# Two edits in a six-section layer program: the exponent inputs of a WKV scan, and the pass that adds an expert layer's sum to its input

## The chip, the cores and the metric

The program runs on the 8 cores of one Trainium2 chip. Each core takes one of the eight batch elements (2048 tokens of 1024 channels) through the whole network. The cores exchange nothing. Time is the device time of the slowest core in microseconds (us).

## What is computed

Two "macaron" layers: half a feed-forward step, an attention step, half a feed-forward step again. Layer 0 has an RWKV feed-forward net and a WKV scan. Layer 1 has a mixture of experts and a linear attention with a 3-tap convolution.

```
x = x + 0.5 * L0_ffn(layernorm(x))       # RWKV channel mix
x = x + L0_attn(layernorm(x))            # time mix, with the WKV scan
x = x + 0.5 * L0_ffn(layernorm(x))
x = x + 0.5 * L1_ffn(layernorm(x))       # shared expert + top-2 of 8 experts, each 1536 wide
x = x + L1_attn(layernorm(x))            # linear attention + 3-tap convolution
x = x + 0.5 * L1_ffn(layernorm(x))
```

The part of the WKV step that the first edit touches, where p is the running maximum:

```
q  = maximum(p, u + k_t)
e1 = exp(p - q)
e2 = exp(u + k_t - q)
y  = (e1 * a + e2 * v_t) / (e1 * b + e2)
```

## The kernel before, in words

**Order.** The host program is recorded as one list of operations (`Prog`). Every operation names its engine and the byte ranges that it reads and writes. `build` walks the list in its order, puts each operation into its engine's queue and places semaphore waits ahead of it wherever ranges overlap. So each engine works in the order of the list. DMAs are issued from two queues: SP (`SYNC`) and POOL (`GP`); the second can cast and accumulate. A DMA also belongs to a named stream (`xin`, `xout`, `acc`, `wt`, `xbf`, ...), and inside a stream a DMA is issued only when the one before it has landed. All of SBUF is one tensor, `arena`, from which the sections carve their tiles with `alloc`, `mark` and `release`. Two sections that use the same bytes wait for each other, and two that don't may overlap. Activations cross from section to section through DRAM (xA to xE).

**`emit_l0attn`** (L0 attention) works in 8 blocks of 256 tokens. `stage1(b + 1)` makes layer norm, the three mixes and the projections k, v and r. Then comes `stage2(b)`, which is the scan, and `stage3(b)`, the output projection. In `stage2`, for channel groups h = 0 to 7: a scan for p into `s_P` (L584), the exponent inputs T1 and T2 as two halves of `s_T12` (L598, L603), one Exp over both (L606), and scans for a and b (L612, L618). Then the second pair of exponent inputs is built on VectorE. L625 makes u + k in eight pieces, L630 makes the maximum q in `s_Q`, L633 and L636 subtract q. After them comes the Exp of L639 and the division (L641 to L663).

**`emit_l1ffn`** (the experts; tag m1 the first time, m2 the second) has nine expert passes, e = 0 for the shared one, each over 4 blocks of 512 tokens. Per block there are 12 pairs of gate and up products (L1285, L1293), activations, and 8 down products (L1319). Each is copied to SBUF by ScalarE (L1327) and added into a DRAM sum `l1f_acc` with an accumulating DMA of 256 KB (L1329, POOL, stream `acc`). After the last expert `finalize(b, b * TB)` runs for the four blocks. It makes x_out = x_in + 0.5 * acc in chunks of two channel groups, four chunks to a block, over two pairs of small buffers. Per chunk SP issues the load of x (L1487), the load of acc (L1490), and after VectorE's multiply-add (L1495) the store (L1498). Both loads are in one stream. Chunk 0 of block 0 reads, by its declared range, what the first down product of the *last* block writes, so the first four chunks run between the last block's accumulations.

**What follows.** After m1 comes `emit_l1attn`. It first issues on POOL the weight loads `l1a_wqT` and `l1a_wkT` (L291), then the load of xD's first block (L870), and VectorE clears three borders (L835, L836, L837). Its layer norm begins with sums on PE (L1057), two copies on ScalarE (L1062, L1065) and subtractions on VectorE (L1069). In bytes of the arena, the finalize buffers lie at 171200 to 187584, behind the second pair of expert weights, and the attention's weight tiles at 159104 to 191872. After m2 nothing follows: its last store ends the program.

Of the kernel before, what the change touches and what calls it, by code (L numbers as in the profile page):

```python
# [7 lines left out]
F32 = mybir.dt.float32  # L8
BF16 = mybir.dt.bfloat16
U8 = mybir.dt.uint8  # L10
AF = mybir.ActivationFunctionType
ALU = mybir.AluOpType
AX = mybir.AxisListType

B, T, C = 8, 2048, 1024
# [9 lines left out]
CH = 8  # L25
# [3 lines left out]
def dram_reg(ap, t0=0, t1=1 << 30):  # L29
    return (ap.tensor.name, 0, 128, t0 * 4, t1 * 4)  # L30
# [464 lines left out]
def emit_l0attn(P, A, nc, x_in, x_out, wk_bf, wv_bf, wr_bf, wo_bf, tm_sb,  # L495
# [80 lines left out]
    def stage2(b):  # L576
# [47 lines left out]
        for h in range(CH):  # L624
            P.dve(lambda nc, h=h: nc.vector.tensor_scalar(  # L625
                s_T12.ap[:, h, TB:2 * TB], kb.ap[:, h, :], tf_sb.ap[:, h:h + 1], None,
                op0=ALU.add),
                [kb.r(b0=h * TB * 2, b1=(h + 1) * TB * 2), tf_sb.r()],
                [s_T12.r(b0=(h * 2 + 1) * TB * 4, b1=(h + 1) * 2 * TB * 4)])
        P.dve(lambda nc, psh=psh, T2=T2: nc.vector.tensor_tensor(  # L630
            s_Q.ap, psh, T2, op=ALU.max),
            [s_P.r(), s_T12.r()], [s_Q.r()])
        P.dve(lambda nc, T2=T2: nc.vector.tensor_tensor(  # L633
            T2, T2, s_Q.ap, op=ALU.subtract),
            [s_T12.r(), s_Q.r()], [s_T12.r()])
        P.dve(lambda nc, psh=psh, T1=T1: nc.vector.tensor_tensor(  # L636
            T1, psh, s_Q.ap, op=ALU.subtract),
            [s_P.r(), s_Q.r()], [s_T12.r()])
        P.act(lambda nc: nc.scalar.activation(s_F12.ap, s_T12.ap, AF.Exp),  # L639
# [572 lines left out]
def emit_l1ffn(P, A, nc, x_in, x_out, consts, psum, psum_bfs, acc_d, y_d, tag):  # L1212
# [49 lines left out]

    def expert_body(e, finalize=None):
        par = e % 2
        wg, wu = s_wg[par], s_wu[par]
        for b in range(NB):
# [48 lines left out]
            for dg in range(4):  # L1315
                for (di, pd) in ((0, psum[4]), (1, psum[7])):
                    dh = dg * 2 + di
                    for hk in range(HK):
# [14 lines left out]
                        [(acc_d.tensor.name, 0, 128, (dh * T + t0) * 4, (dh * T + t0 + TB) * 4)])  # L1333
            if finalize is not None:
                finalize(b, t0)

# [142 lines left out]
    s_wu[1] = A.alloc(f"{tag}_wu1", [128, CH, HALF], BF16)  # L1479
    s_xf = [A.alloc(f"{tag}_xf{i}", [128, 2, TB], F32) for i in range(2)]  # L1480
    s_af = [A.alloc(f"{tag}_af{i}", [128, 2, TB], F32) for i in range(2)]

    def finalize(b, t0):
        for c in range(4):
            dh = c * 2
            xf, af = s_xf[c % 2], s_af[c % 2]
            P.dma('SYNC', 'xin', lambda nc, t0=t0, dh=dh, xf=xf: nc.sync.dma_start(  # L1487
                out=xf.ap, in_=xin_v[:, dh:dh + 2, t0:t0 + TB]),
                [dram_reg(x_in, t0, t0 + TB)], [xf.r()])
            P.dma('SYNC', 'xin', lambda nc, t0=t0, dh=dh, af=af: nc.sync.dma_start(  # L1490
                out=af.ap, in_=acc_v[:, dh:dh + 2, t0:t0 + TB]),
                [(acc_d.tensor.name, 0, 128, (dh * T + t0) * 4,
                  ((dh + 1) * T + t0 + TB) * 4)],
                [af.r()])
            P.dve(lambda nc, xf=xf, af=af: nc.vector.scalar_tensor_tensor(  # L1495
                xf.ap, af.ap, 0.5, xf.ap, op0=ALU.mult, op1=ALU.add),
                [af.r(), xf.r()], [xf.r()])
            P.dma('SYNC', 'xout', lambda nc, t0=t0, dh=dh, xf=xf: nc.sync.dma_start(  # L1498
                out=xout_v[:, dh:dh + 2, t0:t0 + TB], in_=xf.ap),
                [xf.r()], [dram_reg(x_out, t0, t0 + TB)])  # L1500

    load_gu(1, 1)
    for e in range(1, 9):
        if e + 1 < 9:
            load_gu(e + 1, (e + 1) % 2)
        expert_body(e)
        if e + 1 < 9:
            load_wd(e + 1)
    for b in range(NB):
        finalize(b, b * TB)  # L1510
    A.release()
    A.release()
# [258 lines left out]
```

How the kernel before makes its waits and increments, by code:

```python
    def build(self):  # L107
# [60 lines left out]
            if op['stream'] is not None and dma_index[i] > 0:  # L168
                key = ('s', op['stream'])
                v = 16 * dma_index[i]
                if (key not in waits) or waits[key][1] < v:
                    waits[key] = (ssem[op['stream']], v)
            for key, (sem, val) in sorted(waits.items()):
                hk = (e, key)
                if hiwater.get(hk, 0) >= val:
                    continue
                hiwater[hk] = val
                eo.wait_ge(sem, val)
            inst = op['fn'](nc)
            if op['stream'] is not None:
                inst.then_inc(ssem[op['stream']], 16)
            elif i in inc_no:
                inst.then_inc(esem[e], 1)
        for s, cnt in stream_pos.items():
            nc.sync.wait_ge(ssem[s], 16 * cnt)
        return self
```

## Time and profile before

| what | value |
|---|---|
| times of the runs shown | 9126.37 and 8643.79 us, median 8885.08 |
| the profiled execution | 8655.11 us; span of its slowest core (core 1) 8654.1 us |
| spans of all cores | 8596.2 to 8654.1 us |
| mean granted TensorE clock by core | 0.851 to 0.855 |
| busy: PE, DVE, ACT, POOL | 68%, 24%, 18%, 6% of the span |

The span runs from the core's first to its last instruction. Times inside it are counted from its start, on core 1. L numbers are lines of the kernel above. The two executions timed lie far apart, and their median is only the mean of the two. The profiled execution agrees with the lower one.

### The profile page before, as it was taken

The numbers are of one execution on the slowest core, as the hardware profiler recorded it, in microseconds if no ns is written. First come the engines' busy times: TensorE is split into PE (matmuls) and PEld (weight loads), VectorE is DVE, ScalarE is ACT, GpSimd is POOL, SyncE is SP. The second block draws the span as 40 slices with busy tenths as digits, with TensorE's granted clock in tenths as the row PEclk, the third lists the DMA queues.
The fourth block names the chain that finished last, engine by engine and source line by source line (L and its number), as shares of the span: only waits on it lengthen the run. The fifth ranks groups of instructions, "written<-read, shape, count | busy, mean of one in ns | idle before, by whom it ended". The sixth has DMA issues, their size and how long they took to land.

```text
span 8654.1 us, 76030 instructions; the slowest of 8 cores (8596.2 to 8654.1 us)
## 1 busy us (share of the span) xinstructions
PE 5895.6 (68%) x26720; PEld 2644.0 (31%) x26720; DVE 2084.5 (24%) x3666; ACT 1563.7 (18%) x2635; POOL 553.6 (6%) x671
## 2 busy tenths in 40 slices
PE   4533335457878888778893345667889888887892
PEld 1222222123333333333331112223333333333331
DVE  2455564310111111111111352110111111111111
ACT  1122222122111111111110222022111111111110
POOL 0000000000011001000010000000001000011010
PEclk9766667778999999999996776888999999999996
DMA  4310022323453454355234203423454454255234
GB/s 78 78 30 20 20 49 68 71 66 73 74 87 51 78 81 69 59 85 82 44 58 119 49 15 86 97 63 71 79 80 64 68 83 78 46 86 86 45 57 125
DMA packets 344836, 588.15 MB, mean 68 GB/s; under 512 B 18808, under 2 KB 145784, under 8 KB 344464
## 3 DMA queue, kind: packets, MB, share of 16 engines
q0 software_dynamic: 182704, 373.37, 28.9%
q1 hardware_dynamic: 161760, 209.91, 7.9%
q8 instruction: 222, 3.64, 0.2%
q14 instruction: 150, 1.23, 0.1%
HBM read 595.84 MB, written 209.72 MB: 93 GB/s over the span
## 4 chain that ended last, share of the span: by engine, by line
PE 49%; DMA 29%; DVE 9%; ACT 6%; issue 5%; another core or an unknown queue 1%; DVEq 0%; ACTq 0%; SPq 0%; POOLq 0%; POOL 0%
DMA l1f_acc<-arena 20%; PE pb L1285 17%; PE pb L1293 17%; PE pb L1319 3%; PE pb L397 3%; PE pb L564 2%; PE pb L1030 2%; PE pb L418 1%; DMA arena<-xC 1%; DMA arena<-l1f_acc 1%; DVE arena L551 1%; PE pb L673 1%; ACT arena L1073 1%; PE pb L1076 1%
## 5 line engine op out<-in xcount | busy, mean ns | idle before, releaser
L1319 PE MATMUL pb<-arena 128*128 128x512 bf16 x6912 | 1583.4, 387 | 548.2 <-ACT arena L1327 547.6
L1285 PE MATMUL pb<-arena 128*128 128x512 bf16 x6912 | 1664.8, 384 | 112.7 <-ACT arena L1302 75.6
L1293 PE MATMUL pb<-arena 128*128 128x512 bf16 x6912 | 1651.9, 382 | 40.6 <-DMA arena<-l1f_wu 40.6
L1305 DVE TENSOR_TENSOR arena<-pb,arena 128x512 bf16<-128x512 f32 x768 | 530.8, 691 | 3928.4 <-PE pb L1293 2337.4
L1319 PEld LDWEIGHTS pb<-arena 128*128 128x128 bf16 x6912 | 673.6, 99 | 1446.0 <-issue 704.2
L1285 PEld LDWEIGHTS pb<-arena 128*128 128x128 bf16 x6912 | 671.9, 99 | 959.8 <-issue 186.7
L1293 PEld LDWEIGHTS pb<-arena 128*128 128x128 bf16 x6912 | 682.4, 99 | 878.5 <-issue 79.5
L1302 ACT ACTIVATE arena<-pb 128x512 bf16<-128x512 f32 x864 | 517.4, 599 | 2122.1 <-PE pb L1285 2122.1
L1329 POOL DMA_DIRECT2D l1f_acc<-arena x576 | 469.4, 815 | 5031.3 <-ACT arena L1327 2940.2
L1327 ACT COPY arena<-pb 128x512 f32<-128x512 f32 x576 | 337.7, 586 | 2257.4 <-DMA l1f_acc<-arena 1552.9
L1311 DVE TENSOR_TENSOR arena<-arena 128x512 bf16<-128x512 bf16 x864 | 367.5, 425 | 528.1 <-PE pb L1285 324.6
L397 PE MATMUL pb<-arena 128*128 128x512 bf16 x1024 | 259.4, 410 | 145.9 <-DVE arena L383 145.9
L1057 PE MATMUL pb<-arena 128*128 128x512 bf16 x160 | 47.7, 451 | 403.4 <-DMA arena<-xD 188.9
L564 PE MATMUL pb<-arena 128*128 128x256 bf16 x1536 | 204.1, 294 | 146.6 <-DVE arena L551 138.3
L673 PE MATMUL pb<-arena 128*128 128x256 bf16 x512 | 74.0, 319 | 328.7 <-DVE arena L663 328.7
L1076 PE MATMUL pb<-arena 128*128 128x512 bf16 x160 | 71.4, 626 | 253.0 <-ACT arena L1073 253.0
L564 PEld LDWEIGHTS pb<-arena 128*128 128x128 bf16 x1536 | 159.0, 104 | 193.3 <-issue 167.4
L1030 PE MATMUL pb<-arena 128*128 128x512 bf16 x768 | 181.6, 393 | 45.8 <-DMA arena<-l1a_wlep 45.8
L397 PEld LDWEIGHTS pb<-arena 128*128 128x128 bf16 x1024 | 104.0, 102 | 304.6 <-issue 201.5
L844 PE MATMUL pb<-arena 128*128 128x512 bf16 x512 | 128.1, 398 | 84.3 <-ACT arena L851 56.1
L673 PEld LDWEIGHTS pb<-arena 128*128 128x128 bf16 x512 | 56.9, 114 | 345.8 <-issue 330.8
L1057 PEld LDWEIGHTS pb<-arena 128*128 128x128 bf16 x160 | 17.8, 113 | 430.5 <-issue 418.8
(177 smaller groups left out, 2658.3 us busy)
## 6 DMA issues: line engine op xcount, KB each, us to landing
l1f_acc<-arena POOLq DMA_DIRECT2D x576, 256.0 KB, 4.1
arena<-l1f_yd SPq DMA_DIRECT2D x72, 1024.0 KB
arena<-l1f_wd POOLq DMA_DIRECT2D x16, 3072.0 KB, 24.1
arena<-l1f_wg POOLq DMA_DIRECT2D x16, 3072.0 KB, 44.0
arena<-l1f_wu POOLq DMA_DIRECT2D x16, 3072.0 KB, 62.8
arena<-l1f_acc SPq DMA_DIRECT2D x32, 512.0 KB
arena<-x_in SPq DMA_DIRECT2D x4, 2048.0 KB
xA<-arena SPq DMA_DIRECT2D x4, 2048.0 KB, 9.4
```

What stands on the lines that cost most here:

```text
L397: P.pe(lambda nc, h=h, dh=dh, pb=pb, wbf=wbf, src=src: nc.tensor.matmul(pb.ap, wbf.ap[:, h, dh * 128:(dh + 1) * 128], src.ap[:, h, :], sta ...
L564: P.pe(lambda nc, h=h, dh=dh, pb=pb, wbf=wbf, src=src: nc.tensor.matmul(pb.ap[:, 0:TB], wbf.ap[:, h, dh * 128:(dh + 1) * 128], src.ap[:, h ...
L673: P.pe(lambda nc, h=h, dh=dh, pb=pb: nc.tensor.matmul(pb.ap[:, 0:TB], wo_bf.ap[:, h, dh * 128:(dh + 1) * 128], s_sy.ap[:, h, :], start=(h ...
L1030: P.pe(lambda nc, dt=dt, h=h, dh=dh, t0=t0, pb=pb: nc.tensor.matmul(pb.ap, wlep_bf.ap[:, dt * CH + h, dh * 128:(dh + 1) * 128], s_y.ap[:, ...
L1285: P.pe(lambda nc, h=h, mt=mt, pg=pg, wg=wg, ys=ys: nc.tensor.matmul(pg.ap, wg.ap[:, h, mt * 128:(mt + 1) * 128], ys.ap[:, h, :], start=(h ...
L1293: P.pe(lambda nc, h=h, mt=mt, pu=pu, wu=wu, ys=ys: nc.tensor.matmul(pu.ap, wu.ap[:, h, mt * 128:(mt + 1) * 128], ys.ap[:, h, :], start=(h ...
L1302: P.act(lambda nc, pg=pg, sg=sg: nc.scalar.activation(sg.ap, pg.ap, AF.Silu), [pg.r()], [sg.r()])
L1305: P.dve(lambda nc, pu=pu, su=su, cr=cr: nc.vector.tensor_tensor(su.ap, pu.ap, cr.ap, op=ALU.mult), [pu.r(), cr.r()], [su.r()])
L1311: P.dve(lambda nc, mt=mt, sg=sg, su=su: nc.vector.tensor_tensor(s_h.ap[:, mt, :], sg.ap, su.ap, op=ALU.mult), [sg.r(), su.r()], [s_h.r(b0= ...
L1319: P.pe(lambda nc, hk=hk, dh=dh, pd=pd: nc.tensor.matmul(pd.ap, s_wd.ap[:, hk, dh * 128:(dh + 1) * 128], s_h.ap[:, hk, :], start=(hk == 0), ...
L1327: P.act(lambda nc, pd=pd, ab=ab: nc.scalar.copy(ab.ap, pd.ap), [pd.r()], [ab.r()])
L1329: P.dma('GP', 'acc', lambda nc, e=e, dh=dh, t0=t0, ab=ab: nc.gpsimd.dma_start(out=acc_v[:, dh, t0:t0 + TB], in_=ab.ap, accum_op=(ALU.bypas ...
```

## The change

**Edit 1**, in `stage2`: u + k (L625) is made by ScalarE with a per-channel bias. q is not formed any more. VectorE makes the difference D = p - (u + k) once into `s_Q` (L630), and then T2 = min(-D, 0) (L633) and T1 = min(D, 0) (L636) with one tensor operand each. These are the same numbers as u + k - q and p - q.

**Edit 2**, in `emit_l1ffn`: `finalize` with its two pairs of buffers of two channel groups goes. Behind the expert loop the arena is released, and one pair of buffers of all eight groups (`s_xf`, `s_af`, 16 KB each per partition) is placed at its freed bytes, 122048 to 154816. Four rounds load x, load acc, multiply-add and store, 2 MB each. The declared range of the acc load is now the whole sum. The parameter `finalize` of `expert_body`, which nothing passed, is dropped too.

```diff
         for h in range(CH):
-            P.dve(lambda nc, h=h: nc.vector.tensor_scalar(
-                s_T12.ap[:, h, TB:2 * TB], kb.ap[:, h, :], tf_sb.ap[:, h:h + 1], None,
-                op0=ALU.add),
+            P.act(lambda nc, h=h: nc.scalar.activation(
+                s_T12.ap[:, h, TB:2 * TB], kb.ap[:, h, :], AF.Identity,
+                bias=tf_sb.ap[:, h:h + 1]),
...
         P.dve(lambda nc, psh=psh, T2=T2: nc.vector.tensor_tensor(
-            s_Q.ap, psh, T2, op=ALU.max),
+            s_Q.ap, psh, T2, op=ALU.subtract),
             [s_P.r(), s_T12.r()], [s_Q.r()])
-        P.dve(lambda nc, T2=T2: nc.vector.tensor_tensor(
-            T2, T2, s_Q.ap, op=ALU.subtract),
-            [s_T12.r(), s_Q.r()], [s_T12.r()])
-        P.dve(lambda nc, psh=psh, T1=T1: nc.vector.tensor_tensor(
-            T1, psh, s_Q.ap, op=ALU.subtract),
-            [s_P.r(), s_Q.r()], [s_T12.r()])
+        P.dve(lambda nc, T2=T2: nc.vector.tensor_scalar(
+            T2, s_Q.ap, -1.0, 0.0, op0=ALU.mult, op1=ALU.min),
+            [s_Q.r()], [s_T12.r()])
+        P.dve(lambda nc, T1=T1: nc.vector.tensor_scalar(
+            T1, s_Q.ap, 0.0, None, op0=ALU.min),
+            [s_Q.r()], [s_T12.r()])
...
-    s_xf = [A.alloc(f"{tag}_xf{i}", [128, 2, TB], F32) for i in range(2)]
-    s_af = [A.alloc(f"{tag}_af{i}", [128, 2, TB], F32) for i in range(2)]
-
-    def finalize(b, t0):
-        for c in range(4):
-            dh = c * 2
-            xf, af = s_xf[c % 2], s_af[c % 2]
...
+
+    A.release()
+    s_xf = A.alloc(f"{tag}_xf", [128, CH, TB], F32)
+    s_af = A.alloc(f"{tag}_af", [128, CH, TB], F32)
     for b in range(NB):
-        finalize(b, b * TB)
-    A.release()
+        t0 = b * TB
+        P.dma('SYNC', 'xin', lambda nc, t0=t0: nc.sync.dma_start(
+            out=s_xf.ap, in_=xin_v[:, :, t0:t0 + TB]),
+            [dram_reg(x_in, t0, t0 + TB)], [s_xf.r()])
+        P.dma('SYNC', 'xin', lambda nc, t0=t0: nc.sync.dma_start(
+            out=s_af.ap, in_=acc_v[:, :, t0:t0 + TB]),
+            [(acc_d.tensor.name, 0, 128, 0, 1 << 40)], [s_af.r()])
+        P.dve(lambda nc: nc.vector.scalar_tensor_tensor(
+            s_xf.ap, s_af.ap, 0.5, s_xf.ap, op0=ALU.mult, op1=ALU.add),
+            [s_af.r(), s_xf.r()], [s_xf.r()])
+        P.dma('SYNC', 'xout', lambda nc, t0=t0: nc.sync.dma_start(
+            out=xout_v[:, :, t0:t0 + TB], in_=s_xf.ap),
+            [s_xf.r()], [dram_reg(x_out, t0, t0 + TB)])
     A.release()
```

How the queues change. First VectorE in one block of `stage2`, between the scans and the division (`arena` is any tile in SBUF):

```order
 L618 SCALAR_TENSOR_TENSOR arena<-arena 128x256
-L625 TENSOR_SCALAR arena<-arena 128x256 x8
 L630 TENSOR_TENSOR arena<-arena 128x2048
-L633 TENSOR_TENSOR arena<-arena 128x8x256
-L636 TENSOR_TENSOR arena<-arena 128x8x256
+L633 TENSOR_SCALAR arena<-arena 128x8x256
+L636 TENSOR_SCALAR arena<-arena 128x8x256
 L641 TENSOR_TENSOR arena<-arena 128x2048
```

The eight small instructions leave VectorE, and two of the large ones take one tensor instead of two. The eight stand on ScalarE between its two Exps:

```order
 L606 ACTIVATE arena<-arena 128x4096
+L625 ACTIVATE arena<-arena 128x256 x8
 L639 ACTIVATE arena<-arena 128x4096
```

L630 on VectorE now waits for the eighth of them. Next SP behind m1's last expert. Before, this group of three stands there sixteen times, over two channel groups:

```order
L1487 DMA arena<-xC 128x2x512
L1490 DMA arena<-l1f_acc 128x2x512
L1498 DMA xD<-arena 128x2x512
```

After, a group of three stands there four times, over eight channel groups (the line numbers shift by a few):

```order
L1491 DMA arena<-xC 128x8x512
L1494 DMA arena<-l1f_acc 128x8x512
L1500 DMA xD<-arena 128x8x512
```

The order within a group stays. Each x load behind the first now waits for the store ahead of it, because both use the one buffer. Last POOL at the border from m1 to the attention, with the semaphores that each row waits for, before:

```order
L1329 DMA l1f_acc<-arena 128x512 [waits sem_ACT,sem_acc] x32
L291 DMA arena<-l1a_wqT 128x8x1024 [waits sem_DVE,sem_wt,sem_xout]
L291 DMA arena<-l1a_wkT 128x8x1024 [waits sem_wt,sem_xin]
L870 DMA arena<-xD 128x8x512 [waits sem_PE,sem_wtu,sem_xbf]
```

And after:

```order
L1329 DMA l1f_acc<-arena 128x512 [waits sem_ACT,sem_acc] x32
L291 DMA arena<-l1a_wqT 128x8x1024 [waits sem_wt]
L291 DMA arena<-l1a_wkT 128x8x1024 [waits sem_wt]
L870 DMA arena<-xD 128x8x512 [waits sem_PE,sem_wtu,sem_xbf,sem_xout]
```

The order is the same, but the two weight loads no longer wait for the finalize's stores and loads, since its buffers don't lie under their tiles any more. The load of xD's first block waits for the first store.

## Rows read from the trace of the kernel before

**Rows 1.** The page's chain that ended last, by engine (shares of the span)

```profile
PE 49%; DMA 29%; DVE 9%; ACT 6%; issue 5%; another core or an unknown queue 1%; DVEq 0%; ACTq 0%; SPq 0%; POOLq 0%; POOL 0%
```

**Rows 2.** Chain of waits, one block of stage2: start us, us on the chain, what

```profile
790.86 2.09 DVE arena L625 x8
793.04 2.30 DVE arena L630
```

**Rows 3.** Timeline, all engines, ScalarE in that block: start us, us, instruction, idle before

```profile
775.43 3.62 ACT L606 ACTIVATE arena<-arena 128x4096 bf16<-128x4096 f32 x1
...
800.22 3.62 ACT L639 ACTIVATE arena<-arena 128x4096 bf16<-128x4096 f32 x1 [21.18 <-DVE arena L636]
```

**Rows 4.** Single lines: duration ns min/median/max, first and last start us, forms

```profile
L854 DVE TENSOR_SCALAR arena<-arena x64: 426/427/428, 4851.2 to 5109.6; 128x512 f32<-128x512 f32 x64
L851 ACT ACTIVATE arena<-pb,arena x64: 687/688/690, 4850.4 to 5108.8; 128x512 f32<-128x512 f32 x64
L379 DVE TENSOR_TENSOR arena<-arena x8: 4425/4425/4426, 90.9 to 1601.3; 128x4096 f32<-128x4096 bf16 x8
```

**Rows 5.** Groups of instructions by form, 2090 to 2180 us and 430 to 1330 us: busy us, mean ns

```profile
L1420 DVE TENSOR_SCALAR arena<-arena 128x128 f32<-128x128 f32 x1 | 0.2, 227 | 0.1
...
L719 ACT ACTIVATE arena<-arena 128x256 f32<-128x256 f32 x8 | 3.3, 417 | 16.6 <-DVE arena L715 16.6
L719 ACT ACT_TABLE_LOAD x1 | 1.3, 1283 | 2.4 <-DVE arena L715 2.4
```

**Rows 6.** Chain of waits, end of m1 and start of the attention: start us, us, what

```profile
4605.48 4.32 DMA l1f_acc<-arena
...
4610.31 5.85 DMA l1f_acc<-arena
...
4765.92 4.52 DMA arena<-xC
4770.51 3.74 DMA arena<-l1f_acc
...
4779.31 18.60 DMA arena<-l1a_wqT
...
4799.44 22.39 DMA arena<-xD
```

**Rows 7.** Timeline of POOL and of DVE there: start us, us, instruction, idle before

```profile
4648.39 0.84 POOL L1329 DMA_DIRECT2D l1f_acc<-arena  x1 [6.29 <-DMA l1f_acc<-arena]
4779.31 0.93 POOL L291 DMA_DIRECT2D arena<-l1a_wqT  x1 [130.08 <-DMA xD<-arena]
...
4774.34 1.23 DVE L1495 SCALAR_TENSOR_TENSOR arena<-arena 128x1024 f32<-128x1024 f32 x1 [9.01 <-DMA arena<-l1f_acc]
4775.96 1.76 DVE L836 MEMSET arena<- 128x2048 bf16 x1 [0.38 <-DVE arena L835]
4827.00 4.14 DVE L1069 TENSOR_TENSOR arena<-arena 128x512 bf16<-128x512 bf16 x8 [49.25 <-ACT arena L1065]
```

**Rows 8.** Chain of waits, 2 MB transfers with no weight load beside them, in the attention

```profile
5390.92 6.56 DMA xE<-arena
5397.55 7.71 DMA arena<-xD
```

**Rows 9.** DMA issues, 405 to 432 us: KB each, median us to landing

```profile
arena<-l0a_WrT POOLq DMA_DIRECT2D x1, 2048.0 KB, 21.0
xA<-arena SPq DMA_DIRECT2D x1, 2048.0 KB, 21.2
```

**Rows 10.** DMA issues, 4560 to 4860 us, and landing times of the four loads of L870

```profile
xD<-arena SPq DMA_DIRECT2D x16, 512.0 KB, 3.0
...
DMA to landing us min/median/max: 8.4/8.7/22.4
```

**Rows 11.** Chain of waits, last block of m2: start us, us, what

```profile
8474.13 4.63 DMA l1f_acc<-arena
...
8479.27 5.36 DMA l1f_acc<-arena
```

More of the change, by code:

```diff
@@ L1261, in load_wd, with expert_body @@
                 [reg(wd_d.name)], [s_wd.r()])
-    def expert_body(e, finalize=None):
+    def expert_body(e):
         par = e % 2
@@ L1333, in expert_body @@
                         [(acc_d.tensor.name, 0, 128, (dh * T + t0) * 4, (dh * T + t0 + TB) * 4)])
-            if finalize is not None:
-                finalize(b, t0)
     load_gu(0, 0)
@@ L1479, in emit_l1ffn @@
     s_wu[1] = A.alloc(f"{tag}_wu1", [128, CH, HALF], BF16)
-    s_xf = [A.alloc(f"{tag}_xf{i}", [128, 2, TB], F32) for i in range(2)]
-    s_af = [A.alloc(f"{tag}_af{i}", [128, 2, TB], F32) for i in range(2)]
-    def finalize(b, t0):
-        for c in range(4):
-            dh = c * 2
-            xf, af = s_xf[c % 2], s_af[c % 2]
[L1487 to L1500, printed above, removed]
     load_gu(1, 1)
```

## The prediction, made before the changed kernel ran

> **What bounds the kernel now.** I read the chain of waits first, by engine: PE holds 49% of it and DMA 29% [rows 1]. So the program is no one-engine case, and an edit pays only where the chain passes through it. I then looked at three places in the chain and at the engines' timelines around them.
>
> In a block of the L0 attention the chain goes through VectorE without a gap from the scans to the second Exp: L625 begins at 790.86, L630 at 793.04, and the Exp of L639 at 800.22 [rows 2, 3]. ScalarE has nothing to do meanwhile. Its first Exp ends at 779.05 and it sits idle for 21.18 us before L639 [rows 3]. PE waits for the division behind that. So all that VectorE saves there is saved on the path, eight times.
>
> At the end of m1 the chain is a ladder of transfers. It takes eight accumulations one after the other, from 4605.48, then chunk after chunk of the finalize. One chunk takes x and then acc, at 4.52 and 3.74 us [rows 6], then 1.23 us on VectorE [rows 7]. After the last chunk the weight load wqT is issued at 4779.31, and POOL had been idle for 130.08 us before it, waiting for the stores [rows 6, 7]. The second weight load and xD's first block follow from 4799.44, and VectorE's first subtraction of the attention's layer norm begins at 4827.00 after 49.25 us of idleness [rows 6, 7]. At the end of m2 the same ladder runs, from 8474.13 [rows 11], and nothing follows; the span ends at 8654.1.
>
> **The change, edit 1.** Leaving the path: L625, 793.04 - 790.86 = 2.18 us. The three wide instructions take 800.22 - 793.04 = 7.18 us, so 2.39 each, of which 2.30 is on the chain and 0.09 is handover [rows 2, 3]. L630 keeps that. The other two become instructions with one tensor operand. The trace has no such one of 2048 elements in float32, but it has 512 elements at 427 ns (one operation) and 128 at 227 ns (L1420, which has two operations, as the new L633) [rows 4, 5]. The slope is 200 / 384 = 0.52 ns an element, so 2048 cost 427 + 1536 x 0.52 = 1227 ns, with handover 1.32 us. Bounds: 2.39 each (nothing gained, if this shape ran as the old one) and half of 1.32. I take 1.32, since L854 is the same operation. The gain is 2.18 + 2 x (2.39 - 1.32) = 4.3 us a block, in 8 blocks 34.6 us (bounds 17 to 45).
>
> The eight pieces on ScalarE cost 417 ns (same width, float32 to float32) up to 688 ns (twice the width, with a bias like theirs) [rows 4, 5], together 3.3 to 5.5 us. They begin behind the Exp that ends at 779.05 and end by 784.6. L630, which now waits for them, comes up at 790.86. That is 6 us of cover from the scans, and they cost nothing. Behind them on ScalarE is only L639, which waits for VectorE anyway. Without the cover they would cost those 3.3 to 5.5 us a block. A table load costs 1.283 us [rows 5]; if this bias form forced one back to Exp, it could stand on the path, at most 8 x 1.28 = 10 us. L851 and the Exps around it run in the attention as 64 instructions with no table load in their row, so I count none [rows 4].
>
> **Edit 2, the end of m1.** Four terms.
>
> (a) The accumulations. The first interval, with no chunk beside it, is 4610.31 - 4605.48 = 4.83 us; over all seven it is (4648.39 - 4605.48) / 7 = 6.1, because the chunks of the first block run in between [rows 6, 7]. Now no load but x's first, long landed, runs there. So the eighth is issued at 4605.48 + 7 x 4.83 = 4639.3 (not 4648.39) and lands 4.3 later, at 4643.6. If the chunks were not the cause, 9 us of gain go.
>
> (b) The ladder. With nothing beside it a 2 MB load took 7.71 us and a 2 MB store 6.56 [rows 8]. The multiply-add over 4096 elements is 4.43 us, the price of L379 [rows 4]. A handover is 0.1. Round 0: 7.71 + 4.43 + 0.2 = 12.3. Each further round is store, x, acc, multiply-add, nothing overlapping: 6.56 + 7.71 + 7.71 + 4.43 + 0.4 = 26.8. VectorE would be done with the last round at 4643.6 + 12.3 + 3 x 26.8 = 4736.3. Bounds for one transfer: these, and four times a chunk's, 18.1 for x, 15.0 for acc [rows 6] and 12.0 for the store [rows 10]. I take the 2 MB rows, as the same size and queue; the other end is a rival below.
>
> (c) What now runs beside it. The two weight loads and xD's first block no longer wait for buffers. wqT goes out behind the eighth accumulation, at about 4640.2. This is the cover that edit 2 creates, and it is not free. A 2 MB store that ran beside such a load took 21.2 us, and the load 21.0 [rows 9], against 6.56 and 18.60 apart [rows 6, 8]: the transfer of SP lands when the weight load does. So acc's first load lands at 4640.2 + 21 = 4661.2 and not 4651.4 (+9.8). The first store, issued at 4665.8, lands with wkT at 4682.8 and not 4672.4 (+10.4). The second x load shares with xD's first block, alone 8.7 us [rows 10], for which I take +6. Together +26, and VectorE is done at 4762. Bounds: 0, and the loads' own time, 18.6 + 18.6 + 8.7 = 46.
>
> (d) The start of the attention. By 4762 all three loads have long landed, and PE and ScalarE have done L1057 to L1065. VectorE first clears its borders (1.76 us [rows 7], with the two small ones and handovers 2.3) and begins L1069 at 4764.6, not 4827.00. Gain 62 us (bounds 42 to 88). The tile of k lies under the finalize buffers, but its first write comes a whole q block later, when the last store has landed.
>
> **Edit 2, the end of m2.** There are no later loads here. The eighth accumulation is issued at 8474.13 + 5.14 (the first interval [rows 11]) + 6 x 4.83 = 8508.3 and lands at 8512.6. Round 0 takes 12.3, three rounds 80.4, the last store 6.7: the end is 8612.0, not 8654.1. Gain 42 us (bounds 25 to 50).
>
> The Trainium skill ("DMA: Bandwidth & Descriptors", section Bandwidth) wants at least 1 MiB in a transfer, and its fit for one from the POOL queue is 2.0 us plus bytes / 436e3 per us. That makes 6.8 us of 2 MB, an estimate by that page; over 14 loads and 7 stores on the path the sum would come out 11 us lower, at 8505. The rows above, 7.71 and 6.56, are from SP's queue, and I stay with them.
>
> **The sum.** 34.6 + 62 + 42 = 139 us. The profiled execution took 8655.1 (span 8654.1), so 8516. Against the median of the runs shown, 8885.08, that is not to be held: it is the mean of two runs 480 us apart, and the forecast is for an execution like the profiled one.
>
> **The rivals.**
>
> *Slower: large transfers without a second buffer.* Before, the store of a chunk and VectorE's work lay beside the next x load. Now every step waits for the one before. If what 8 cores can pull at once is the limit, a 2 MB transfer costs four chunks: +10.4 us for each of the 6 x loads on the path, +7.3 for each of the 8 acc loads and +5.4 for each of the 7 stores, 159 us together. That gives 8516 + 159 = 8675, slower by 20 us. It decides from 139 / 21 = 6.6 us more per transfer. For it: during the finalize all cores are in the same stage. Against it: [rows 8] come from a stage in which the cores work alike, too. The Trainium skill ("Trainium Kernel Development and Optimization", section Best Practices) has the rule to double-buffer so that DMA and compute overlap; by that rule alone the time would go this rival's way. What the rows give for the lost cover here is 4.43 + 6.56 a round, and it is in my sum.
>
> *The loads disturb nothing.* (c) is 0: 8490. For it: 4.43 us a round and each landing leave the DMA engines free. Against it: [rows 9].
>
> *The attention's start doesn't move as said.* The loads finish only behind the finalize, for a wait or a queue that I did not see. Then VectorE is done at 4736, the last store has landed at 4743, and what was 4827.00 - 4779.31 = 48 us still follows, so L1069 begins at 4791 and the gain is 36 instead of 62: 8542. Against it are POOL's waits in the order.
>
> *Edit 1 gives half.* One-tensor instructions at 2.39 us: 8533.
>
> **How the numbers follow.** The forecast, 8516, within 20 us: 0.66. Large transfers slow, up to slower: 0.10 (in part only, around 8590, mostly). No disturbance: 0.10. The start not moved: 0.07. Half of edit 1: 0.07. About what a measurement of this kernel can tell from no change is 2%, here 173 us. 139 us is under it. Only the upper bounds of two terms together pass it: faster 0.14. Slower by over 2% needs more than the slow rival gives: 0.03. Within 2%: 0.83. The range reaches from both good bounds, 8470, to the middle of the slow rival, 8585.
>
> **What would show it.** Right: L633 and L636 at about 1.23 us; eight activations behind L606, ended before the scans do; no new table load; L639 some 4.3 us earlier after the scans; acc intervals of 4.8 us; wqT issued within 2 us of the eighth accumulation; loads of 7 to 8 us in the rounds of m2, and slow ones (15 to 21 us) in m1's first round and a half; about 105 us from the last accumulation's issue to the end of m2. Wrong: L633 or L636 at 2.29; 2 MB loads over 12 us in m2; L1069 waiting for POOL's loads instead of VectorE's own work; a longer time in the expert passes, which nothing here touches.

## The result, and the profile after

The changed kernel's executions stand to those of the kernel before at 0.9876, with a 95% interval of 0.9856 to 0.9895, so it is 1.2% faster: some 107 us, and the same by the bound of 2%. The profiled execution took 8550.24 us, with a span of 8549.2 us on its slowest core, against 8655.1 and 8654.1 before. The medians over all executions are 8915.33 us after and 8932.59 before; many executions of every kernel here are disturbed, with one die at a lower clock, so these medians say nothing of a difference this small, and where a profile shows such a die I read the cores of the other. 8915.33 lies outside the range that was forecast, 8550.24 inside it. The forecast was a gain of 139 us and 105 to 112 came. The rest of this document is about the missing 30.

| stretch, mean of the 8 cores, us | before | after | difference | forecast |
|---|---|---|---|---|
| start to the last block's L379 (all of stage 2 in it) | 1601.0 | 1554.6 | -46.4 | -34.6 |
| of it: first L606 to last L639 | 750.24 | 709.65 | -40.6 | -34.6 |
| from there to m1's last block (dense layer, experts) | 2986.4 | 2985.3 | -1.1 | 0 |
| m1, first to eighth accumulation of the last block | 43.3 | 32.2 | -11.1 | -9 |
| m1, eighth accumulation to the attention's L1069 | 176.3 | 138.4 | -37.9 | -53 |
| attention | 724.9 | 725.9 | +1.0 | 0 |
| m2 up to its last block | 2911.9 | 2922.5 | +10.6 | 0 |
| m2, first to eighth accumulation | 43.4 | 32.2 | -11.2 | -9 |
| m2, eighth accumulation to the end | 137.3 | 121.6 | -15.7 | -33 |

The eight main rows (the second row is a part of the first and not counted) add up to -111.8, which is the difference of the cores' mean spans. 5.5 of the first row's 46.4 us fall ahead of the first L606, and no edit touches that part. They lie between the fourth L379 and the first L606: this piece took 206.6 us before and 201.6 after, and 202.9 to 207.3 in late_weights, small_clear, acc_src and acc_rows, with the same code there. The rows of the expert passes differ by as much as 30 us on one core with no edit in them: on core 1, the slowest, m1's fell by 14.6 and m2's rose by 30.4. Over the profiles of this study in which nothing of the expert passes was edited, the means (of eight cores, in e1_only of four) run from 2750 to 2766 us for m1's and from 2912 to 2939 for m2's. So the span of one execution cannot settle 10 us, and I read the stretches by themselves.

The page after, its first line and its chain by engine, answers to [rows 1]:

```profile
span 8549.2 us, 75816 instructions; the slowest of 8 cores (8482.9 to 8549.2 us)
...
PE 50%; DMA 29%; DVE 9%; ACT 6%; issue 5%; another core or an unknown queue 1%; DVEq 0%; ACTq 0%; POOLq 0%; SPq 0%; POOL 0%
```

The shares have hardly moved. A change of 1.2% doesn't show at this height, and DMA still holds 29% of the chain.

The chain of waits after, in a block of the L0 attention, answers to [rows 2] (start us, us on the chain, what):

```profile
780.42 0.64 DVE arena L618
781.06 2.19 DVE arena L630
...
783.35 1.24 DVE arena L633
...
784.68 1.24 DVE arena L636
...
786.01 3.62 ACT arena L639
```

The timeline of ScalarE in the same block answers to [rows 3] (start us, us, instruction, and the idle time before it in brackets):

```profile
765.63 3.62 ACT L606 ACTIVATE arena<-arena 128x4096 bf16<-128x4096 f32 x1
769.34 3.30 ACT L625 ACTIVATE arena<-arena 128x256 f32<-128x256 bf16 x8
786.01 3.62 ACT L639 ACTIVATE arena<-arena 128x4096 bf16<-128x4096 f32 x1 [13.36 <-DVE arena L636]
```

L630 now follows the last scan at once, and L633 and L636 take 1.24 us of the chain each instead of 2.30. The eight pieces of L625 stand on ScalarE, take 3.30 us, and are over at 772.64, which is 8.4 us before L630 wants them. No table load stands between them and the Exps. From L606's start to L639's start is 20.38 us, where it was 24.79 [rows 3].

The end of m1 after, in the chain of waits, answers to [rows 6]:

```profile
4546.68 3.95 DMA l1f_acc<-arena
...
4551.14 4.00 DMA l1f_acc<-arena
...
4578.17 4.86 DMA l1f_acc<-arena
4583.19 23.52 DMA arena<-l1f_acc
...
4606.87 4.44 DVE arena L1497
4611.43 15.85 DMA xD<-arena
4627.35 12.94 DMA arena<-xC
4640.36 10.12 DMA arena<-l1f_acc
...
4655.07 7.08 DMA xD<-arena
4662.22 8.80 DMA arena<-xC
4671.08 11.51 DMA arena<-l1f_acc
```

And the timelines of POOL and of VectorE there answer to [rows 7]:

```profile
4578.17 0.84 POOL L1329 DMA_DIRECT2D l1f_acc<-arena  x1 [3.65 <-DMA l1f_acc<-arena]
4578.71 1.24 POOL L291 DMA_DIRECT2D arena<-l1a_wqT  x1
...
4720.60 4.14 DVE L1069 TENSOR_TENSOR arena<-arena 128x512 bf16<-128x512 bf16 x8 [0.17 <-DVE arena L837]
```

wqT now goes out 0.54 us behind the eighth accumulation instead of 130.9 us, and VectorE goes from its own clearing of the borders straight into L1069 (0.17 us of idleness instead of 49.25). Between the two stands the ladder, and there the loads of the sum take 10.12 and 11.51 us where I had counted 7.71.

The chain at the end of m2 after, where nothing runs beside the ladder, goes on from [rows 11]:

```profile
8432.64 11.88 DMA arena<-l1f_acc
...
8449.20 7.16 DMA x_out<-arena
...
8456.43 8.71 DMA arena<-xE
...
8465.21 11.25 DMA arena<-l1f_acc
...
8496.83 10.12 DMA arena<-l1f_acc
```

The two later loads of the sum take 10.12 and 10.24 us. The four together take 43.5 us instead of 4 x 7.71 = 30.8 (+12.7), three x loads 24.9 instead of 23.1 (+1.8), and the stores some 3 more. That is the whole difference between 121.1 us on this core and the 103.7 of the forecast. One sign of being right had been loads of 7 to 8 us in these rounds, and it did not come. The same holds on the other seven cores: loads of the sum 10 to 12 us, x loads 7.8 to 10, stores 6.9 to 7.8.

### The profile page after: what moved, and what is told of

Its sections match the earlier page's. It is cut to its first block, busy times and chain, and to the rows that moved or that the text cites. A ratio compares the mean times of both kernels' runs of the same rounds, so it can differ in the third digit from the quotient of the medians.

```text
span 8549.2 us, 75816 instructions; the slowest of 8 cores (8482.9 to 8549.2 us)
## 1 busy us (share of the span) xinstructions
PE 5904.1 (69%) x26720; PEld 2643.8 (31%) x26720; DVE 2046.3 (24%) x3578; ACT 1592.4 (19%) x2699; POOL 553.1 (6%) x671
## 4 chain that ended last, share of the span: by engine, by line
PE 50%; DMA 29%; DVE 9%; ACT 6%; issue 5%; another core or an unknown queue 1%; DVEq 0%; ACTq 0%; POOLq 0%; SPq 0%; POOL 0%
DMA l1f_acc<-arena 20%; PE pb L1285 18%; PE pb L1293 17%; PE pb L1319 4%; PE pb L397 3%; PE pb L564 2%; PE pb L1030 2%; PE pb L418 1%; DMA arena<-l1f_acc 1%; DVE arena L551 1%; DMA arena<-xC 1%; ACT arena L1073 1%; PE pb L1076 1%; PE pb L673 1%
## 5 line engine op out<-in xcount | busy, mean ns | idle before, releaser
L1319 PE MATMUL pb<-arena 128*128 128x512 bf16 x6912 | 1582.6, 387 | 555.7 <-ACT arena L1327 555.2
L1285 PE MATMUL pb<-arena 128*128 128x512 bf16 x6912 | 1672.0, 386 | 104.7 <-ACT arena L1302 68.5
L1293 PE MATMUL pb<-arena 128*128 128x512 bf16 x6912 | 1650.3, 382 | 39.0 <-DMA arena<-l1f_wu 39.0
L1327 ACT COPY arena<-pb 128x512 f32<-128x512 f32 x576 | 337.7, 586 | 2264.1 <-DMA l1f_acc<-arena 1510.8
L397 PE MATMUL pb<-arena 128*128 128x512 bf16 x1024 | 261.0, 411 | 145.9 <-DVE arena L383 145.9
L564 PE MATMUL pb<-arena 128*128 128x256 bf16 x1536 | 203.9, 293 | 146.6 <-DVE arena L551 138.3
L1076 PE MATMUL pb<-arena 128*128 128x512 bf16 x160 | 70.9, 622 | 322.0 <-ACT arena L1073 322.0
L673 PE MATMUL pb<-arena 128*128 128x256 bf16 x512 | 71.5, 311 | 292.6 <-DVE arena L663 292.5
L1057 PE MATMUL pb<-arena 128*128 128x512 bf16 x160 | 49.3, 463 | 287.6 <-DMA arena<-xD 76.4
L564 PEld LDWEIGHTS pb<-arena 128*128 128x128 bf16 x1536 | 158.6, 104 | 193.5 <-issue 167.2
L1030 PE MATMUL pb<-arena 128*128 128x512 bf16 x768 | 181.6, 393 | 44.8 <-DMA arena<-l1a_wlep 44.8
L844 PE MATMUL pb<-arena 128*128 128x512 bf16 x512 | 127.3, 396 | 84.7 <-ACT arena L851 56.2
L673 PEld LDWEIGHTS pb<-arena 128*128 128x128 bf16 x512 | 55.3, 111 | 308.8 <-issue 294.9
L418 PE MATMUL pb<-arena 128*128 128x512 bf16 x512 | 124.7, 409 | 26.1 <-DVE arena L413 26.1
## 6 DMA issues: line engine op xcount, KB each, us to landing
arena<-l1f_wg POOLq DMA_DIRECT2D x16, 3072.0 KB, 43.4
```

The costliest lines, as they stand in the source:

```text
L397: P.pe(lambda nc, h=h, dh=dh, pb=pb, wbf=wbf, src=src: nc.tensor.matmul(pb.ap, wbf.ap[:, h, dh * 128:(dh + 1) * 128], src.ap[:, h, :], sta ...
L564: P.pe(lambda nc, h=h, dh=dh, pb=pb, wbf=wbf, src=src: nc.tensor.matmul(pb.ap[:, 0:TB], wbf.ap[:, h, dh * 128:(dh + 1) * 128], src.ap[:, h ...
L673: P.pe(lambda nc, h=h, dh=dh, pb=pb: nc.tensor.matmul(pb.ap[:, 0:TB], wo_bf.ap[:, h, dh * 128:(dh + 1) * 128], s_sy.ap[:, h, :], start=(h ...
L1030: P.pe(lambda nc, dt=dt, h=h, dh=dh, t0=t0, pb=pb: nc.tensor.matmul(pb.ap, wlep_bf.ap[:, dt * CH + h, dh * 128:(dh + 1) * 128], s_y.ap[:, ...
L1285: P.pe(lambda nc, h=h, mt=mt, pg=pg, wg=wg, ys=ys: nc.tensor.matmul(pg.ap, wg.ap[:, h, mt * 128:(mt + 1) * 128], ys.ap[:, h, :], start=(h ...
L1293: P.pe(lambda nc, h=h, mt=mt, pu=pu, wu=wu, ys=ys: nc.tensor.matmul(pu.ap, wu.ap[:, h, mt * 128:(mt + 1) * 128], ys.ap[:, h, :], start=(h ...
```

## The experiments

The theory after the result was this: the two edits add up; the ladder's form is as forecast; and one 2 MB load, that of the sum, is slower than the other because of where its bytes lie or because they have just been written. The rivals: the edits disturb one another; it is the transfers' size; it is the weight loads beside them.

**Each edit alone.** e1_only has edit 1 with the finalize of the kernel before; e2_only has edit 2 with VectorE's four lines for the exponent inputs (L625 to L636) as before. Of each edit, the telling lines:

```diff
 # e1_only: the finalize of the kernel before
-    s_xf = A.alloc(f"{tag}_xf", [128, CH, TB], F32)
-    s_af = A.alloc(f"{tag}_af", [128, CH, TB], F32)
+    s_xf = [A.alloc(f"{tag}_xf{i}", [128, 2, TB], F32) for i in range(2)]
+    s_af = [A.alloc(f"{tag}_af{i}", [128, 2, TB], F32) for i in range(2)]
...
 # e2_only: the division of the kernel before
-            s_Q.ap, psh, T2, op=ALU.subtract),
+            s_Q.ap, psh, T2, op=ALU.max),
...
```

Expected of e1_only:

> Edit 1 alone; the finalize is that of the kernel before. Theory (the edits don't touch each other): the stretch from the first Exp of L0's stage 2 to the last one takes 710 us as in the changed kernel and not 750, and everything at the ends of m1 and m2 is as before: from the eighth accumulation of m1's last block to the attention's first subtraction 176 us, from m2's to the end 137. Span about 8654 - 41 = 8613. Rival (part of the gain at the start comes from elsewhere, such as loads placed otherwise): the stretch stays above 715 us.

Expected of e2_only:

> Edit 2 alone; VectorE still makes u + k and the maximum. Theory: the stretch in L0's stage 2 takes 750 us as before; at the end of m1 138 us from the eighth accumulation to the attention's first subtraction, at the end of m2 122 us to the end, accumulation chains of 32 us instead of 43. Span about 8654 - 65 = 8589. Rival (edit 1 shifts the cores against each other and that slows the ladders): the two ends take 125 and 105 us, nearer to what was predicted for them.

e1_only (cores 4 to 7): first L606 to last L639 709.4 us, and the ends as before, 43.6 + 184.1 us at m1 and 44.6 + 136.8 at m2. The 184.1 is 8 more than expected: two of the four cores took 178.5 and 179.0 us, the other two 189.0 and 189.8, and why is open. The groups by form on its core 4 show the new instructions at their price (busy us, mean ns of one):

```profile
L625 ACT ACTIVATE arena<-arena 128x256 f32<-128x256 bf16 x64 | 26.4, 494 | 0.7
...
L633 DVE TENSOR_SCALAR arena<-arena 128x2048 f32<-128x2048 f32 x8 | 9.8, 1227 | 0.8
```

e2_only (cores 0 to 3): the stretch of stage 2 is 750.0 and 750.3 us on cores 1 and 0, m1's end 32.8 + 137.7, m2's end 32.9 + 122.0. These are the numbers of the kernel before in the one place and of the changed kernel in the other. (On cores 2 and 3 the stretch of stage 2 is 761.8 and 758.5 us. From L606 to L639 they take 24.79 us a block like the others; what is longer lies mostly between the output products and L698, in the store and the load.) Edit 1 is worth 41 us and edit 2's ends 49 + 27 us, and they add up.

**The weight loads taken from beside the ladder.** An unused tile ahead of the finalize's two buffers pushes them under the tiles of the attention's weights, so that these loads wait again.

```diff
     A.release()
+    A.alloc(f"{tag}_gap", [128, 40256], U8)
     s_xf = A.alloc(f"{tag}_xf", [128, CH, TB], F32)
```

> The changed kernel with its two large buffers moved up by 40256 bytes, so that they lie under the attention's weight tiles again and its two weight loads wait for the last store. Theory (the weight loads beside the ladder cost its first round and a half 26 us, and having them early is worth 48): m1's first acc load takes 10 to 12 us and not 24, its first store 7 and not 16, VectorE is done with the ladder about 26 us sooner after the eighth accumulation than in the changed kernel, and the attention's first subtraction comes about 55 us after that; from the eighth accumulation to it 138 - 26 + 52 = 164 us, so the span grows by about 26. Rival (the ladder is slow by itself and the loads disturb little): the acc load stays at 20 us or more, and the stretch takes 185.

Its chain of waits on its slowest core, from m1's eighth accumulation on:

```profile
4610.85 11.95 DMA arena<-l1f_acc
...
4627.45 7.33 DMA xD<-arena
4634.86 8.71 DMA arena<-xC
...
4748.23 21.13 DMA arena<-xD
```

The first load of the sum falls from 23.52 us to 11.95, the first store from 15.85 to 7.33, the x load behind it from 12.94 to 8.71. This is 24 us between these two cores, and 21 from the means of the eight (the load 20.9 to 11.1, the store 14.9 to 7.2, the x load 11.8 to 8.7). It is term (c) of the prediction, which said 26. The sum's load is still at 11.95 with nothing beside it, so the weight loads are not what keeps it over 10 us. What is won is lost again behind: the attention's L1069 comes 166.2 us behind the eighth accumulation instead of 138.4, because weights and xD now stand at the end. So freeing the weights early is worth 28 us net, after the 21 to 24 that they cost. The profiled execution took 8602.74 us, 53 more than the changed kernel's where 26 were expected; the stretch gives 28 of it, and the rest lies in stretches that no edit touches.

**Small chunks, clear of the weights.** The 16 chunks of the kernel before, with their buffers where edit 2 has them.

```diff
+    s_xf = [A.alloc(f"{tag}_xf{i}", [128, 2, TB], F32) for i in range(2)]
+    s_af = [A.alloc(f"{tag}_af{i}", [128, 2, TB], F32) for i in range(2)]
     for b in range(NB):
...
+        finalize(b, b * TB)
```

> Edit 1, and the finalize of the kernel before with its 16 chunks and two pairs of small buffers, placed where edit 2 puts its buffers, clear of the attention's weights. Theory (edit 2's two parts are separate: the place brings the early weight loads, the size brings a shorter ladder and undisturbed accumulations): accumulation chains stay at 43 us, end of m2 137 us as before, and at the end of m1 the 48 us of loads go and the chunks beside the loads get slower by 25 to 45: 150 to 170 us instead of 176. Rival (the size brings nothing and the place all): the end of m1 takes 138 us or less, as in the changed kernel.

Its chain of waits on its slowest core, one chunk of m1 (the x load, the load of the sum, the multiply-add):

```profile
4742.06 4.72 DMA arena<-xC
4746.85 3.81 DMA arena<-l1f_acc
4750.75 1.24 DVE arena L1493
```

Accumulations 44.6 us, then 161.6 to L1069; m2 43.6 + 135.0. So at m1 the better place of the buffers alone gives 176.3 - 161.6 = 15 us, and the larger transfers 23 us more. At m2, where place plays no part, the size gives all of the difference, 135.0 to 121.6 us. The accumulations get their 11 us from the size too, or rather from the chunks of the first block no longer standing between them: with chunks they take 44.6 us, without 32.2. The profiled execution took 8611.91 us.

**What the sum's load reads.** At m1 it is made to read the stage's input, laid out in rows of 8 KB per channel; at m2 it reads m1's sum, which has the layout of m2's own but was written some 4 ms earlier. The new values are thus not the sums; the sizes and the order stay.

```diff
+    src_v = xin_v if tag == 'm1' else other_acc.rearrange('p (h t) -> p h t', h=CH)
...
-            out=s_af.ap, in_=acc_v[:, :, t0:t0 + TB]),
+            out=s_af.ap, in_=src_v[:, :, t0:t0 + TB]),
...
```

> The changed kernel, in which the finalize of m1 reads x_in a second time where it should read the sum, and that of m2 reads the sum of m1, which lies in DRAM just as its own but was written 3.8 ms before. So x_out leaves the experts' sum out (m1) or takes a wrong one (m2); waits and sizes are the same. Theory (a load of acc takes 10 to 12 us instead of 8 because of how the sum lies in DRAM, 64 KB from partition to partition where x has 8 KB): the second loads of m1's last two rounds take 7.8 to 9 us, those of m2 10 to 12 as before. Rival 1 (because it was just written by accumulating DMAs): m2's fall to 8 us too. Rival 2 (because it is the second load in a row, or the other cores are in the way): m1's stay at 10 to 12.

Its chain of waits, first m1's second and third round, in which each x load is followed by the load that stands for the sum's, then m2's first two rounds:

```profile
4647.34 9.04 DMA arena<-xC
...
4676.52 8.62 DMA arena<-xC
...
8408.45 10.61 DMA arena<-l1f_acc
...
8441.06 10.49 DMA arena<-l1f_acc
```

In the layout of x the same load takes 9.04 and 8.62 us; in the layout of the sum, from bytes written long ago, 10.61 and 10.49. So how fresh the bytes are doesn't matter (m2), and the layout is what fits (m1). But m1's second load reads the very bytes that the x load ahead of it has just read, which could favour it too; the next run takes that away. m1's stretch shrank from 138.4 to 129.6 us, and m2's stayed at 122.2.

**The sum laid out like x.** The same tensor, seen as rows of 8 KB per channel: the partition's stride in DRAM is then 8 KB instead of 64 KB, and every piece is 2 KB long as before. By the code, a load's 1024 pieces start 8 KB apart in the same 8 MB either way; what changes is which partition gets which piece.

```diff
-    acc_v = acc_d.rearrange("p (h t) -> p h t", h=CH)
+    acc_v = acc_d.rearrange("p (q t) -> (p q) t", q=CH).rearrange(
+        "(h p) t -> p h t", p=128)
```

> The changed kernel with the experts' sum laid out in DRAM as x is: channel h*128+p in a row of its own, 8 KB from partition to partition; everything is computed as before. Theory (layout): acc loads take 7.8 to 9 us, so m2's stretch from the eighth accumulation to the end takes 122 - 4 x 2.8 = 111 us, m1's to the first subtraction 138 - 3 x 2.8 = 130 or somewhat less. Rival (recent accumulation or neighbours): 122 and 138 as in the changed kernel. The accumulating DMAs keep their 4.0 us if their time is their latency.

Its chain of waits at the end of m2, and from its page ScalarE's group of the eviction and the row of the accumulating DMAs (KB each, median us to landing):

```profile
8736.09 9.00 DMA arena<-l1f_acc
...
8765.96 8.50 DMA arena<-l1f_acc
...
8823.20 8.02 DMA arena<-l1f_acc
```

```profile
L1328 ACT COPY arena<-pb 128x512 f32<-128x512 f32 x576 | 337.0, 585 | 2578.7 <-DMA l1f_acc<-arena 1912.5
...
l1f_acc<-arena POOLq DMA_DIRECT2D x576, 256.0 KB, 4.7
```

The same two rows of the changed kernel's page:

```profile
L1327 ACT COPY arena<-pb 128x512 f32<-128x512 f32 x576 | 337.7, 586 | 2264.1 <-DMA l1f_acc<-arena 1510.8
...
l1f_acc<-arena POOLq DMA_DIRECT2D x576, 256.0 KB, 4.0
```

The loads are at 8.0 to 9.0 us, as forecast, and the end of m2 at 112.0 us instead of 121.6; m1's stretch is 132.2 instead of 138.4. On all eight cores the sum's loads in m2 take 7.8 to 9.1 us, where they took 10 to 12. Only the layout differs, so the layout is shown to be the cause, and the size is not: 2 MB are loaded both times. But the one execution of this kernel took 8843.94 us. The accumulating DMA, which after the change landed in a median of 4.0 us, takes 4.7 in this layout. There are 576 of them; ScalarE's eviction waited 1912.5 us for them instead of 1510.8, and each of the two expert stages, m1 and m2, is about 150 us longer (2901.6 and 3069.6, against at most 2766 and 2939 above). The cores were not slow all over: the attention between the two took 722.5 us, against 725.9. I had counted on nothing there. The layout that costs the ladder 2 to 3 us a load saves the expert passes 0.7 us an accumulation.

**The finalize inside the last expert.** The block b of the finalize stands in the last expert's block b+1, between gate and down products, and its load of the sum waits only for its own block's accumulations. Only the last block's round is left behind the pass.

```diff
+            if hook is not None and b > 0:
+                hook(b - 1)
             for dg in range(4):
...
-            [(acc_d.tensor.name, 0, 128, 0, 1 << 40)], [s_af.r()])
+            [(acc_d.tensor.name, 0, 128, (h * T + t0) * 4, (h * T + t0 + TB) * 4)
+             for h in range(CH)], [s_af.r()])
...
+    expert_body(8, finalize)
+    finalize(NB - 1)
```

> The changed kernel with the round of block b run inside the last expert's block b+1, with the sum's ranges declared block by block; only the last block's round is left behind the last accumulation. Theory (the ladder costs its time only because it stands after all the work, and its buffers lie in bytes that the last expert doesn't use): m2 from the eighth accumulation to the end 5 + 10.5 + 4.5 + 7.3 = 27 us instead of 122; m1 to the first subtraction about 50 instead of 138, bound by wqT, wkT and xD's first block; accumulation chains 32 to 45 us; span about 8549 - 95 - 88 = 8366, 4% below before. Rival (the round's loads stop the expert passes: SP's queue holds back the next block's y, or the accumulations beside it grow past the block's 72 us): up to 30 us a block come back, three times in each section, and the span is 8450 to 8540.

Its chains of waits, end of m1 on core 1, where the weights and xD's first block now stand between the last accumulation and L1069:

```profile
4604.63 4.00 DMA l1f_acc<-arena
...
4609.67 20.65 DMA arena<-l1a_wqT
...
4631.78 26.78 DMA arena<-xD
...
4663.73 0.44 DVE arena L1069
```

and on the slowest core the end of m2:

```profile
8416.83 10.28 DMA arena<-l1f_acc
```

From the eighth accumulation to L1069 it takes 56.3 us instead of 138.4, at the end of m2 26.7 instead of 121.6; the accumulations take 41.1 and 40.1 instead of 32.2, because transfers of the round stand between them again. The profiled execution took 8439.85 us, short of the 8366 that were forecast and just under the rival's 8450. By the means of the eight cores it is 131 us less than the changed kernel: the two ends give 82 + 95, and 17 go back in the accumulations, 19 between the last L379 and m1's last block, and 14 ahead of it, where nothing was edited.

The same kernel timed once more:

> The kernel of the run hidden once more, timed against the kernel before in more rounds. Its profiled execution had taken 8439.85 us. If what its trace showed is right (m1's stretch from the eighth accumulation to the attention's first subtraction 56 instead of 176 us, m2's end 27 instead of 137, the accumulations of both stages some 4 us shorter, stage 2 41 us shorter, against the kernel before), the sum is about 120 + 110 + 4 + 41 = 275 us less than before, under it what the round's transfers cost the expert passes, so a ratio of 0.968 to 0.975. If the low profile was chance of the expert passes, 0.98 or more.

In its profile (cores 4 to 7) the two ends are at 58.2 and 26.6 us. The executions compared, over both runs, are 8409.74, 8429.47, 8439.85 and 8498.79 us, against 8634.07, 8635.09, 8639.55 and 8673.79 of the kernel before on the same two chips. The means, 8444.5 and 8645.6, stand at 0.977: 200 us less than before, where the changed kernel is 107 less. It beats both: all four lie below 8524.16, the lowest of the changed kernel. 0.977 lies between the two cases written down, 0.975 and less or 0.98 and more, and there is no interval for it, so which of the two it is nearer to stays open.

## Why the prediction was right and wrong

*What bounds the kernel, and where the edits touch the chain:* right. The chain passed through each place named, and the two edits add up.

*Edit 1:* right in its steps. L633 and L636 cost 1227 ns each, as the slope gave; the pieces on ScalarE took 3.30 us, covered with 8.4 us to spare; no table load came. The chain from L606 to L639 lost 4.41 us a block against 4.3 forecast, 35.3 us in eight. The stretch lost 40.6. The other 5.3 us are not in the sum. Most of them lie in PE's products behind each block's L639: on core 1, where they come to 6.0, 2.8 us in the output products L673 and 1.4 in the projections L564. In the groups by form over the stage, before and then after,

```profile
L673 PE MATMUL pb<-arena 128*128 128x256 bf16 x448 | 65.4, 321 | 279.2 <-DVE arena L663 279.2
```

```profile
L673 PE MATMUL pb<-arena 128*128 128x256 bf16 x448 | 62.5, 311 | 247.5 <-DVE arena L663 247.4 <-DVE arena L680 0.2
```

the busy time of the seven blocks whose output products lie in the stretch fell from 65.4 to 62.5 us. (The products overlap, so their mean ns can't be multiplied by their number.) The stretches' granted clock, from the same stage before and after (us, busy times of PE, weight loads, VectorE, ScalarE and POOL, then the clock, DMA share, GB/s):

```profile
553.00:1303.00 750.00, 241.77 (x1696) 182.22 (x1696) 434.39 (x691) 181.09 (x216) 4.90 (x5) 0.63 0.12 29
```

```profile
547.00:1257.00 710.00, 242.68 (x1744) 183.91 (x1742) 394.91 (x622) 210.58 (x286) 4.38 (x5) 0.66 0.13 31
```

It rose from 0.63 to 0.66, that is, less of the stage at the lower level, 1.2 GHz, with PE idle for 247.5 us instead of 279.2 ahead of these products. Before, the 64 of a block took 9.7 to 10.0 us in some blocks and 8.7 in others; after, 8.8 to 9.2 in all. Their time goes with the clock granted over the 10 us around them: before, 9.90 us at 0.71 (block at 813.38) and 8.66 at 0.83 (block at 703.29); after, 8.96 at 0.81 (block at 799.16). That the shorter pause is what keeps the clock up fits these rows, but no run changes the pause alone, so this cause is argued and not shown.

*Term (a):* right; 11 us came instead of 9, since on core 1 an accumulation follows the last after 4.50 us and not 4.83.

*Term (b), the ladder:* this is the step that failed. It said "with nothing beside it a 2 MB load took 7.71 us" and used the figure for x and for the sum alike, "as the same size and queue". The row behind it [rows 8] is a load of xD, in x's layout. The sum lies with 64 KB from partition to partition, and its load takes 10 to 12 us. The experiments put this down to the layout: in m1's last rounds the same load from x's layout took 8.2 to 9.0 (acc_src), in m2 the sum in x's layout 8.0 to 9.0 (acc_rows), and old bytes in the sum's layout 10.5 to 11.1. The sum's chunk had been the faster of the two before, 3.74 against 4.52 us [rows 6], so nothing in the rows spoke of it; but each x chunk was issued while the store of the chunk before was still on its way, so these rows don't compare the two loads on like terms. The bound of four chunks, 15.0, had the slower load in, and only the value taken was wrong. x loads and stores were undersized by 0.6 to 0.8 us each. On core 1 these sizes together are all of the 17.4 us missing in m2 (12.7 by the loads of the sum, 1.8 by x loads, 3 by stores), and in m1's three later rounds 12.2 of the 17.1 missing (9.4 by the loads of the sum).

*Term (c):* right in size: 26 forecast, 21 to 24 measured by late_weights. The other 4.8 us missing at m1 have come by the landing of the first x load behind it, 62.1 us after the eighth accumulation's issue where the forecast's steps give 57.3. The weight load beside it took 26.1 us (from its issue to that of the next, 4578.71 to 4604.81) and not 21, and the sum's first load landed with it, as the prediction had the two tied.

*Term (d):* right. POOL's three DMAs no longer waited for the finalize's end, and L1069 stood right behind VectorE's own work.

*The rival of slow large transfers* was the right direction at a fifth of its price: 2 to 4 us more for a load of the sum, not 7.3. That all cores share what can be moved isn't needed for it: in acc_rows all eight cores read 2 MB of the sum in 7.8 to 9.1 us. The 6.8 us that the prediction estimated by the Trainium skill ("DMA: Bandwidth & Descriptors"; the fit stands in its section "Anatomy of one DMA — SWDGE (gpsimd) path", not in Bandwidth) was further off than the rows: the loads of m2's ladder took 7.8 to 12 us.

*The rest:* the sum of the errors is -6 (edit 1) - 4 (accumulations) + 15 (m1) + 17 (m2) = 22 us by the stretches' means. That leaves 117. On core 1 the expert passes took 16 us back by their drift, and the profiled execution's 105 is what stays, within 4 us. That it came as near to the forecast as it did is in part luck: the 10 us too many in edit 1 and the accumulations cover a third of the 32 us by which the ladders were undersized. The number 8516 was also aimed at an execution like the profiled one, "not to be held" against the median. Against 8550.24 the range holds; against the median measured it misses by 330 us. The prediction set that median aside and forecast an execution like the profiled one; of its sum, the step that failed is the load of the sum in term (b).

## What to carry to other kernels

Before a duration is carried from one transfer to another, compare how both lie in DRAM, not only their bytes and queue. A layout is chosen for the access that happens most: here 576 accumulations outweigh eight loads. And merging small transfers into large ones without a second buffer gained 27 us at the end of m2 (11 of them by leaving the accumulations alone), while moving all but the last round under the matmuls gained 114 there, four times that: look for cover before size.

## What the runs showed of the hardware that was not expected

With nothing beside them, in m2, the same 2 MB with pieces of 2 KB read in 10.1 to 11.9 us at 64 KB from partition to partition (after, core 1) and in 8.0 to 9.0 at 8 KB (acc_rows, core 6); the accumulating DMA of 256 KB goes the other way, 4.0 us at 64 KB and 4.7 at 8 KB. Why, no run here says. For chunks of 512 KB no such loss showed, 3.74 us for the sum's and 4.52 for x's [rows 6], but x's had a store beside them. And a 2 MB load on SP's queue beside a weight load on POOL's took 23.52 us against 11.95, and the weight load 26.1 against the 18.60 of [rows 6]: on these cores the ladder paid 11.6 us and the weight load 7.5, while the two one after the other would take 30.5. By the means of the eight cores it is 20.9 against 11.1 us, and 23.1 against 17.0.
